# Decoder layer with routed experts: the expert loop runs 71 tiles in place of 72

**Profiler page.** How to read it: one execution, slowest core, us unless ns; L and a number is a source line. 1 busy time by engine, 2 the same in 40 slices (tenths; PEclk the granted TensorE clock), 3 DMA queues, 4 the chain that set the end, 5 groups by cost and what they waited for, 6 DMA issues and landing times.

```text
span 750.7 us, 22145 instructions
## 1 busy us (share of the span) xinstructions
PE 671.5 (89%) x7069; PEld 577.8 (77%) x7070; DVE 471.4 (63%) x1697; ACT 371.6 (50%) x925; POOL 292.4 (39%) x456
## 2 busy tenths in 40 slices
PE   5999999996999999999999998779999999999920
PEld 5999999995777777777777776558888888888820
DVE  3667788876667776777777774664444454444435
ACT  2455555553344555445444543555555555555507
POOL 8456767663002322223222234403333343334333
PEclk9999999997899999999999998799999999999975
DMA  7799992005855455554445430641111111111145
GB/s 203 137 205 200 203 199 53 0 1 127 196 141 121 126 136 136 126 121 119 119 122 132 117 79 31 183 124 45 43 44 42 42 42 42 49 42 42 32 156 198
DMA packets 116617, 80.30 MB, mean 107 GB/s; under 512 B 42072, under 2 KB 105440, under 8 KB 116576
## 3 DMA queue, kind: packets, MB, share of 16 engines
q1 hardware_dynamic: 111072, 68.68, 40.7%
q0 software_dynamic: 4352, 8.99, 4.1%
q10 hardware_dynamic: 1152, 2.10, 0.7%
HBM read 40.06 MB, written 37.57 MB: 103 GB/s over the span
## 4 chain that ended last, share of the span: by engine, by line
PE 76%; DVE 8%; issue 5%; ACT 5%; DMA 3%; SPq 2%; ACTq 0%; POOL 0%; DVEq 0%; POOLq 0%
PE bank L994 14%; PE bank L1010 9%; PE bank L741 6%; PE bank L1001 5%; PE bank L722 3%; PE bank L849 3%; PE bank L848 3%; PE bank L844 3%; PE bank L823 3%; PE bank L860 3%; PE bank L826 2%; PE bank L864 2%; PE bank L767 2%; PE bank L778 2%; ACT f_o L1230 2%
## 5 line engine op out<-in xcount | busy, mean ns | idle before, releaser
L1148 ACT ACTIVATE pT<-bank 128x512 f32<-128x512 f32 x128 | 76.4, 597 | 70.8 <-PE bank L849 66.7
L1403 DVE TENSOR_REDUCE mx<-bank 128x4 f32<-128x512 f32 x128 | 86.3, 687 | 36.8 <-PE bank L826 23.0
L994 PE MATMUL bank<-w_all,xeh 128*128 x288 | 108.8, 419 | 0.0
L330 POOL TENSOR_TENSOR spare_pool<-minus_half 1x1 f32<-1x1 f32 x88 | 16.1, 183 | 207.8 <-DVE y_out L1575 118.4
L645 POOL DMA_INDIRECT parts<-y_out,part_i x72 | 70.8, 983 | 31.8 <-issue 30.5
L1010 PE MATMUL bank<-w_all,hT 128*128 x576 | 76.3, 275 | 0.9 <-DVE y_out L1575 0.9
L848 PE MATMUL bank<-stack 72*128 72x128 bf16 x512 | 73.6, 221 | 0.0
L849 PE MATMUL bank<-nm_T,sel_max 128*128 128x128 bf16 x512 | 73.5, 220 | 0.0
L1010 PEld LDWEIGHTS bank<-w_all,hT 128*128 128x128 f32 x576 | 70.0, 192 | 1.3 <-issue 1.3
L625 POOL DMA_INDIRECT slots<-row,slot_i x64 | 62.7, 979 | 19.5 <-issue 19.2
L1568 DVE TENSOR_TENSOR hid<-sg,bank 128x512 f32<-128x512 f32 x72 | 49.5, 687 | 29.8 <-ACT sg L1217 26.7
(11 more groups left out here) (256 smaller groups left out, 1795.7 us busy)
## 6 DMA issues: line engine op xcount, KB each, us to landing
stack<-scr SPq DMA_DIRECT2D x192, 96.0 KB
slots<-pad_rows SPq DMA_DIRECT2D x8, 2145.0 KB, 28.6
xs_in<-slots SPq DMA_DIRECT2D x72, 65.0 KB, 1.8
y_in<-parts SPq DMA_DIRECT2D x16, 256.0 KB, 5.7
scr<-qk_part SPq DMA_DIRECT2D x16, 192.0 KB, 2.3
scr<-qk_part SPq DMA_DIRECT2D x32, 96.0 KB, 2.4
x_nat<-in_x_dram SPq DMA_DIRECT2D x8, 256.0 KB, 5.5
a_in<-x_nat SPq DMA_DIRECT2D x16, 128.0 KB
```

The source lines that it names most:

```text
L994: last = pe.matmul(b[:, :], xx[q][:, :], mine[:, w + part, :], start=(z_ == 0), stop=(z_ == 2))
L1148: nc.scalar.activation(pT[j][:, g, :], bank[4 + g % 2][:, :], ACT.Exp, scale=HD ** -0.5).then_inc(p_r, 1)
L1403: nc.vector.tensor_reduce(mx[j][:, HG * g:HG * g + HG], bank[2 + g % 2][:, :].rearrange("p (h k) -> p h k", h=HG), AX_X, ALU.max).then_inc ...
```

**Timings so far.**

| what | value |
|---|---|
| median of 3 runs | 752.55 us |
| the profiled execution | 752.55 us |
| its span in the trace | 750.7 us |
| TensorE busy with matmuls | 671.5 us (89%) |
| VectorE, ScalarE, GpSimd busy | 471.4, 371.6, 292.4 us |
| chain that ended last | TensorE 76%, VectorE 8%, issue 5%, ScalarE 5%, DMA 3% |
| gate and up products (line 994) on that chain | 14% |
| down products (line 1010) on that chain | 9% |
| transposes of the hidden tile (line 1001) on that chain | 5% |

**Reference program.**

```python
routing_weights = jax.nn.softmax(x @ router_w.T, axis=-1)
top_k_weights, top_k_index = jax.lax.top_k(routing_weights, 2)
w_full = jnp.sum(jax.nn.one_hot(top_k_index, 8) * top_k_weights[..., None], axis=1)
def expert_step(acc, ew):
    gw, uw, dw, w = ew                       # F = 512, H = 128
    hid = _silu(x @ gw.T) * (x @ uw.T)
    return (acc + w[:, None] * (hid @ dw.T), None)
out, _ = jax.lax.scan(expert_step, zeros, (gate_w, up_w, down_w, w_full.T))
x = _layernorm(x + out)
```

**Patch.** The number of tiles that the steps run over becomes 71, one less: 8192 / 128 + 8 - 1. With 8 experts and 8192 rows in all, at most 7 experts' partial tiles can come on top of 64. The number of turns and the length of the table are now computed by rounding 71 up to a multiple of four, which is 72, so the loop keeps its bounds and the table its length. Steps for tile 71 fall out of the written-out last turns on every engine. The final stage's wait counts the scatters of each buffer by themselves (18, 18, 18, 17), and the rule by which the last down products find their expert goes by the table's length as before.

```diff
@@ -207,28 +207,30 @@
         early.close()
         own.pop()
 
-        NTILE = TOKENS * TOPK // P + NE
+        DEPTH = 4
+        NTILE = TOKENS * TOPK // P + NE - 1
+        ROUNDS = -(-NTILE // DEPTH)
+        NTAB = ROUNDS * DEPTH
         PAD_ROW = NE * CAP
         slots = nc.dram_tensor("slots", (PAD_ROW + NE * P, WIDE), F32, kind="Internal").ap()
         parts = nc.dram_tensor("parts", (TOKENS * TOPK + 2 * NE * P, D), F32, kind="Internal").ap()
-        tile_no = sb("tile_no", [1, NTILE])
+        tile_no = sb("tile_no", [1, NTAB])
         cnt = sb("cnt", [1, NE])
         ntile = sb("ntile", [1, NE])
         start = sb("start", [1, NE + 1])
         coef = sb("coef", [1, NE])
-        passed = sb("passed", [1, NTILE, NE])
-        passed_c = sb("passed_c", [1, NTILE, NE])
-        tile_e = sb("tile_e", [1, NTILE])
-        tile_r = sb("tile_r", [1, NTILE])
-        tile_col = sb("tile_col", [1, NTILE], I32)
-        tile_row = sb("tile_row", [1, NTILE], I32)
+        passed = sb("passed", [1, NTAB, NE])
+        passed_c = sb("passed_c", [1, NTAB, NE])
+        tile_e = sb("tile_e", [1, NTAB])
+        tile_r = sb("tile_r", [1, NTAB])
+        tile_col = sb("tile_col", [1, NTAB], I32)
+        tile_row = sb("tile_row", [1, NTAB], I32)
 
         minus_half4 = sb("minus_half4", [P, 4])
         experts_ws = ExitStack()
         own.append(experts_ws)
         w_all = sb("w_all", [P, 5, NE * F], F32R)
         wg, wu, wd = (w_all[:, 0, :], w_all[:, 1, :]), (w_all[:, 2, :], w_all[:, 3, :]), w_all[:, 4, :].bitcast(F32)
-        DEPTH = 4
         xs_in = [sb(f"xs_in{q}", [P, WIDE]) for q in range(DEPTH)]
         w_place = [sb(f"w_place{q}", [P, 2]) for q in range(DEPTH)]
         half_x = [sb(f"half_x{q}", [P, D]) for q in range(DEPTH)]
@@ -342,10 +344,10 @@
                             step(i, (u + ahead) % DEPTH, turn + (u + ahead) // DEPTH)
             rounds(-1)
             rounds(0)
-            with eng.Fori(1, NTILE // DEPTH - 1) as turn:
+            with eng.Fori(1, ROUNDS - 1) as turn:
                 rounds(turn)
-            rounds(NTILE // DEPTH - 1)
-            rounds(NTILE // DEPTH)
+            rounds(ROUNDS - 1)
+            rounds(ROUNDS)
 
         def rounds_of_pairs(eng, half):
 
@@ -495,7 +497,7 @@
 
 
             for q in range(DEPTH):
-                sp.wait_ge(p_sc[q], 16 * NTILE // DEPTH)
+                sp.wait_ge(p_sc[q], 16 * len(range(q, NTILE, DEPTH)))
             by_token = parts[0:TOKENS * TOPK, :].rearrange("(k g s m) d -> s k g m d", k=TOPK, s=P, m=4)
 
             def load_y(g):
@@ -634,7 +636,7 @@
                             scatter(n - 2, p, b, k)
             rounds_of_pairs(pool, half)
             pool.wait_ge(early_done, 5)
-            const3(nc.gpsimd.iota(tile_no[:, :], pattern=[[1, NTILE]], base=0, channel_multiplier=0, allow_small_or_imprecise_dtypes=True))
+            const3(nc.gpsimd.iota(tile_no[:, :], pattern=[[1, NTAB]], base=0, channel_multiplier=0, allow_small_or_imprecise_dtypes=True))
             const3(nc.gpsimd.memset(minus_half4[:, :], -0.5))
             assert made[0] == C3N
             for i in range(1, 4):
@@ -1002,7 +1004,7 @@
                 last.then_inc(m_ht, 1)
 
             def down(i, q, turn):
-                last_two = isinstance(i, int) and i >= NTILE - 2
+                last_two = isinstance(i, int) and i >= NTAB - 2
                 mine = w_all[:, 4:5, bass.ds(cols[q if last_two else (q + 2) % DEPTH - 2], F)].bitcast(F32)
                 pe.wait_ge(m_hT, i + 1)
                 wait(pe, m_y, i)
@@ -1543,10 +1545,10 @@
                 link(nc.vector.tensor_tensor(start[:, e + 1:e + 2], start[:, e:e + 1], ntile[:, e:e + 1], ALU.add))
             link(nc.vector.tensor_scalar(coef[:, :], ntile[:, :], -float(P), float(CAP), ALU.mult, ALU.add))
 
-            link(nc.vector.tensor_tensor(passed[:, :, :], start[:, None, 1:NE + 1].to_broadcast([1, NTILE, NE]),
-                                         tile_no[:, :, None].to_broadcast([1, NTILE, NE]), ALU.is_le))
+            link(nc.vector.tensor_tensor(passed[:, :, :], start[:, None, 1:NE + 1].to_broadcast([1, NTAB, NE]),
+                                         tile_no[:, :, None].to_broadcast([1, NTAB, NE]), ALU.is_le))
             link(nc.vector.tensor_reduce(tile_e[:, :], passed[:, :, :], AX_X, ALU.add))
-            link(nc.vector.tensor_tensor(passed_c[:, :, :], passed[:, :, :], coef[:, None, :].to_broadcast([1, NTILE, NE]), ALU.mult))
+            link(nc.vector.tensor_tensor(passed_c[:, :, :], passed[:, :, :], coef[:, None, :].to_broadcast([1, NTAB, NE]), ALU.mult))
             link(nc.vector.tensor_reduce(tile_r[:, :], passed_c[:, :, :], AX_X, ALU.add))
             link(nc.vector.scalar_tensor_tensor(out=tile_row[:, :], in0=tile_no[:, :], scalar=float(P), in1=tile_r[:, :],
                                                 op0=ALU.mult, op1=ALU.add))
```

**Outcome.** About level: a run takes 0.49% less time than it did.

| | before | after |
|---|---|---|
| median of 8 runs each | 751.92 us | 748.68 us |
| lowest and highest | 750.46 and 753.20 us | 745.69 and 750.51 us |
| ratio, with 95% interval | | 0.9951 (0.9933 to 0.9970) |
| the profiled execution | 752.55 us | 748.53 us |
| its span | 750.7 us | 746.7 us |

The kernel became faster by about 0.5%. The two medians alone stand at 0.9957, inside the interval of the ratio.

A forecast was written before the change was run, and what follows sets the result against it. The prediction took TensorE to set the pace in the expert stage, with tiles running one behind the other. It summed 752.55 - 2.82 = 749.7 us, a gain of 0.37%, with a range of 748.7 to 751.0 us.

The forecast's parts named there:

- The saving is 2.82 us: End of the expert stage: dropping tile 71 removes 2.71 us of iteration and 0.11 us of input turn, all on TensorE's path.
- The drain stays as it was, moved forward by one tile: After the last tile's products: tile 70 ends in a 1.17 us down product and 2.27 us scatter transfer, no new wait.
- The loop keeps its 16 turns and only the written-out end is shorter: Expert stage loop: same 16 turns and 72 table entries, work ahead costs the same; only the peeled end gets shorter.
- The starting level and the width of the range: Whole kernel: start at 752.55 us; measured times before, 751.57 to 753.20 us, gave the larger part of the range.
- The other side: TensorE's granted clock falls to half speed for a further 6 us or so, returning the 2.82 us; about 753.5 us.

**Why the forecast had the mechanism and missed the range.**

**The main cause.** Dropping tile 71 takes one tile's period of TensorE work off the end of the expert stage. Measured from one down product in the middle of the loop to the end of the last down product, the kernel takes 145.90 and 145.98 us with 72 tiles (two traces) and 143.12 and 143.21 us with 71 (two traces): 2.78 us less, 0.37% of the time. (The down product is that of a hidden tile with its expert's last matrix; the landmark is the one that starts at 573.71 us in the kernel before.)

| kernel | first gate product starts | from it to the landmark | landmark to end of last down product | from there to the end of the span | span |
|---|---|---|---|---|---|
| 72 tiles | 499.70 | 74.01 | 145.90 | 31.1 | 750.7 |
| 72 tiles, again | 500.63 | 74.47 | 145.98 | 30.4 | 751.5 |
| 71 tiles | 499.28 | 73.75 | 143.12 | 30.6 | 746.7 |
| 71 tiles, again | 501.04 | 73.83 | 143.21 | 31.4 | 749.5 |

The fourth column parts the kernels by far more than two traces of one kernel differ. Start and final stage overlap. In the third column both traces with 71 tiles lie lower, but the change is not the reason: two further kernels with 72 tiles, one without the last tile's scatter and one with four of its matmuls left out, have 73.74 and 73.64 us there.

The distance is less exact than its two pairs suggest. In the six traces with 71 and 72 tiles the same ten turns' worth of the loop, from the landmark on, take 121.04 to 121.36 us. From the down product that ends them to the end of the last one it is 24.61 and 24.62 us with 72 tiles, 22.00 and 21.86 us with 71: the tile is worth 2.6 to 2.8 us there.

**"The saving is 2.82 us": right.** It was summed from the row of the last tile's iteration (1.38 us of gate and up products, 0.44 us of turning a hidden tile, 0.89 us of a down product) and 0.11 us for its input turn. 2.78 us were measured, or 2.6 to 2.8 us by the shorter distance. With tile 71's gate and up products cut from six matmuls to two and everything else kept, the stage's end came 0.85 us sooner, counted from a down product in the last loop turn (1.1 us sooner, counted from the landmark), so these products were on the path. With only its scatter left out, the final stage began 1.85 us earlier: that much of the gain is the tile's own down product, which waits for VectorE to copy out the result of the tile before it. The other 0.9 us is tile 71's work ahead of tile 70's down product.

**"The drain stays as it was, moved forward by one tile": right but for 0.1 us.** After the change it shows the same two down products of 1.17 us and a scatter transfer of 2.26 us. From the start of the last tile's gate products to the end of its down product it takes 6.59 and 6.49 us, against 6.43 us in both traces with 72 tiles: in one trace the wait ahead of the last down product is 0.40 us in place of 0.24 us, in the other the down product before it takes 1.23 us. Why is open. The new wait in the final stage, for a buffer whose scatter landed long before, costs under 0.1 us.

**"The loop keeps its 16 turns and only the written-out end is shorter": right.** A turn in the loop takes 12.13 us; the stretch of four tiles that ends in the written-out turn takes 11.65 us, mostly because TensorE's gap at the register loads is 0.17 us there and 0.52 us in the loop; a kernel with 68 tiles, one loop turn less, was 12.22 us shorter from the landmark on. The change to 71 tiles doesn't touch a loop turn, so this didn't enter its sum.

**The starting level and the width of the range: wrong.** The sum began at 752.55 us, the median of three runs, and the lower end of the range, 748.7 us, stood only 1.0 us below the forecast of 749.7 us, as far as the lowest of those three runs lies below their median. Over 8 runs the kernel before has a median of 751.92 us, 0.63 us lower; 751.92 - 2.82 = 749.1 us. With this start the same range would have reached from 748.1 to 750.4 us and held the result. The remaining 0.4 us to 748.68 us lie inside the spread of the changed kernel, whose 8 runs go from 745.69 to 750.51 us. A second set of runs gave medians of 749.30 us against 750.85 us, 1.55 us apart, with a ratio of 0.9964 (0.9944 to 0.9984); both intervals hold 1 - 2.78 / 751.92 = 0.9963. So the 3.24 us between the first medians and the 1.55 us between the second fit a tile's 2.78 us and chance. That the result fell 0.02 us outside the range and not inside it is chance too; that the range had room for so little of it is not.

**Why so much chance.** Two traces of the changed kernel have spans of 746.7 and 749.5 us, 2.8 us apart. Of this, 1.76 us are the start of the first gate product (499.28 and 501.04 us), and 0.87 us the final stage. The profile shows TensorE's clock taking part in the first. In the windows (start:end us, length, busy us of TensorE, its weight loads, VectorE, ScalarE and GpSimd, granted clock of TensorE, DMA share, GB/s), for the changed kernel the second time:

```profile
494.00:501.00 7.00, 3.27 (x15) 2.93 (x16) 4.50 (x10) 3.55 (x6) 0.00 (x0) 0.76 0.20 51
```

and for the kernel before the second time:

```profile
494.00:501.00 7.00, 3.65 (x16) 3.13 (x17) 4.15 (x9) 3.88 (x8) 0.00 (x0) 0.57 0.17 39
```

Between the end of the table (`tile_col`) and the first gate product these two traces spend 6.7 us (494.32 to 501.04 us, 493.95 to 500.63 us); the first trace of the changed kernel and that of the kernel before, with a granted clock of 0.90 and 0.98 there, spend 5.6 us. The last twelve transposes of expert weights stand in between. Here they are for the kernel before, from the timeline, first trace and second (start us, us, engine, line, operation, idle time before it and what ended it):

```profile
494.93 1.66 PE L957 MATMUL bank<-ident,w_nat 128*128 128x128 f32 x12 [1.84 <-DVE w_all L1521]
...
494.81 2.62 PE L957 MATMUL bank<-ident,w_nat 128*128 128x128 f32 x12 [1.99 <-DVE w_all L1521]
```

TensorE had stood idle for almost 2 us before both. In the 8 us ahead of this window, from 486 to 494 us, it was busy 5.25 us in each trace, at a granted clock of 1.00. Then the first trace stayed near that level until 501 us (0.98) and fell to 0.60 from 501 to 505 us; the second was lower at once, 0.57 and then 0.50, which is its lower level, 1.2 GHz. The twelve transposes take 1.66 us in the first trace of either kernel and 2.62 and 2.79 us in the second, and these 1.0 to 1.1 us are the difference between 5.6 and 6.7 us. Why the clock fell earlier in one execution than in the other is open. The Trainium skill, "TensorE: Matmul & The Clock Gate", Part 1, says that the warm-up of one and the same kernel differs from run to run; the traces agree, with 4.45 and 4.86 us for the first two tiles' products in two traces of the kernel before.

The 0.87 us of the final stage are a wait for its reads of `parts`. The second addition of the changed kernel, first trace and second:

```profile
724.95 0.69 DVE L1584 TENSOR_TENSOR fin<-y_in 128x512 f32<-128x512 f32 x1 [0.57 <-DMA y_in<-parts]
...
727.76 0.69 DVE L1584 TENSOR_TENSOR fin<-y_in 128x512 f32<-128x512 f32 x1 [1.52 <-DMA y_in<-parts]
```

It starts 5.53 and 6.42 us after the first read. Why the reads land later in one execution is open.

**The other side.** The feared way to no gain, a further stretch at the slower clock, is real as a term of about 1 us in single executions. It was seen in one of two traces of each kernel and does not decide the comparison. Its forecast was also added up wrongly: 2.82 us and a little more on top of 749.7 us give about 752.7 us and not 753.5 us.

**What to carry to other kernels.**

In a pipeline bound by one engine, a trip that is dropped is worth that engine's period in that very place: here four tiles took 12.13 us in the loop and 11.65 us at the written-out end, and the drain behind them moved with the end. When the expected gain is near 0.4%, take the starting level from more than three runs and the range from the spread of single runs of both kernels, since it can be as large as the gain; and check the mechanism by a distance between two landmarks inside the trace, which here repeated within 0.1 us in two pairs of traces, and within 0.3 us over six traces, where the spans of one kernel differed by 2.8 us.

**What the runs showed of the hardware that was not expected.**

- The granted clock just ahead of the expert stage differed between executions of the same kernel, 0.98 and 0.57 in the window from 494 to 501 us. In the next 4 us it was 0.60 and 0.50, and from 505 us on it was 1.00 and 0.99.
- On the chain the last down products take 1.17 us against 0.89 us inside the loop, for the same eight matmuls at a granted clock of 1.00. Most of this is lost overlap: in the timeline of the kernel before, a down product ahead of the drain runs from 712.12 to 713.18 us, 1.06 us, the first 0.17 us of it while the matmuls ahead of it still end, and one in the drain takes 1.15 us with nothing ahead of it to run under. The last 0.09 us are not explained, and none of this was tried by itself.
